# Quartered table splits, a ninth one-hot table for the last two blocks, tables loaded first, and five tiles gathered row by row, in a DLRM tower

## The chip, the cores and the metric

The kernel runs on 1 core of one Trainium2 chip. Its engines are TensorE (PE, with PEld for its weight loads), VectorE (DVE), ScalarE (ACT), GpSimd (POOL) and SyncE (SP, which here only issues DMAs). The metric is device time in microseconds of the whole program, the median of several runs. The profile is of one execution, whose own time is known beside its span.

## The reference

There are 2048 samples. Each has 26 table numbers and a dense row of 128 floats. The tables have 128 columns and 1000, 1250, 12500 or 125000 rows.

```python
e = jnp.stack([tbl_0[ids[:, 0]], ..., tbl_25[ids[:, 25]]], axis=1)     # 2048 x 26 x 128
combined = jnp.concatenate([e, r_dense_x[:, None, :]], axis=1)          # 27 features
interact = jnp.einsum('bfd,bgd->bfg', combined, combined)
z = interact[:, _TRIU_I, _TRIU_J]                                       # 351 products of pairs
h = jnp.concatenate([z, r_dense_x], axis=1)                             # 479
h = jnp.maximum(h @ W_top1 + b_top1, 0.0)                               # 512
h = jnp.maximum(h @ W_top2 + b_top2, 0.0)                               # 256
y = h @ W_top3
```

## The kernel before

The 2048 samples are 16 tiles of 128, and two tiles (t = 0 and 1) make a block, s = 0 to 7. Every engine has its own program, written out in the order in which it runs; semaphores tie them together. There is no scheduler.

**Features come in three ways.** Eight of the tables with 1000 rows (`ONEHOT`, in pairs `LOOKUPS`) lie in SBUF from the start, each split by ACT and DVE into a high part `table_hi` (L840) and a low part `table_lo` (L1020), both of 125 partitions x 8 x 128. For a block, DVE builds a one-hot matrix per table (`build`, eight instructions on L879) and PE multiplies it with the high and the low part (`lookup_part`, L445: 16 matmuls of 256 columns per table and block). The row numbers for this stand in `ids_all`; for the first block PE and ACT spread them over the partitions, for the later ones SP does it by a DMA from a copy in DRAM (`spread_ids`, L337), 125 partitions wide. The other 18 tables are gathered by POOL: one indirect DMA per table and tile (L395), 128 rows each, into `rows`, which has room for two tiles. PE transposes the rows into PSUM (`rows_fill`, L472) in six groups (`GROUPS`), and ACT copies them on into `features` (`drain_rows`). In three of the tiles, (s, t) = (3, 1), (5, 1) and (7, 1), table 21 is not gathered by POOL. SP fetches it with one small DMA per row (`load_rows`, L356 and L360), in batches of 16 whose numbers it first loads into registers.

**What a block does on PE.** For tile 0 the six fills, between them half of layer 1's dense part (L518) and the transposes of the previous tile's products (`z_fill`, L478). ACT makes the high part of these and DVE the low part (`low_z`, L927), and only then PE does the other half of L518 and layer 1 (L524). Then come the 8 gram groups of tile 0 (L501), which alternate with half of the next block's lookups (`gram_beside_lookups`), the fills of tile 1 mixed with layer 2 (L535), the grams of tile 1 with the other half of the lookups. ACT copies each gram group to SBUF (four small copies, `drain_gram`). DVE transposes and packs them (`pack`), and ends layer 3.

**The start.** SP issues the load of `gather_ids`, six loads that bring the numbers again in another order (`ID_RUNS`), the eight tables, 28 pieces of W_top1 (L330), then the spread for block 1, and the other weights. DVE casts the numbers (L1015), PE transposes them, ACT copies them (its first instruction, so its function table is loaded there), and DVE then alternates `split(k)` (L1020) and `build(0, k)` for k = 0 to 7. PE does lookups 0 to 5 as they become ready, the six fills of tile 0, lookups 6 and 7, and then the first gram (L501).

## Time and profile before

| | us |
|---|---|
| median of 3 runs | 396.85 (396.52 to 397.24) |
| profiled execution, own time | 396.85 |
| its span | 395.1 |
| PE matmul busy | 361.6 (92% of the span) |
| PE weight load busy | 345.1 (87%) |
| POOL busy | 281.6 (71%) |
| ACT busy | 247.1 (63%) |
| DVE busy | 208.8 (53%) |

The profiled execution took 1.75 us more than its span. The granted TensorE clock was 1.00 of full speed throughout, that is the upper level of 2.4 GHz. A row of the timeline has the start and the length of an instruction, or of several that follow each other (x8), and in square brackets the idle time of the engine ahead of it and what ended that. The busy share says little here by itself: PE is busy nearly always, and so is POOL when the fixed gap between two gathers is counted with them.

### The profile page before, as it was taken

How to read it: one execution, taken by the hardware profiler on the slowest of the kernel's cores; microseconds unless marked ns; L12 is line 12 of the kernel's file. 1: busy time of each engine (PE TensorE's matmuls, PEld its weight loads, DVE VectorE, ACT ScalarE, POOL GpSimd, SP SyncE). 2: the span in 40 equal slices, each digit the busy share in tenths (PEclk: the TensorE clock that was granted, in tenths of full speed). 3: DMA queues.
4: the chain of work that ended last, by engine and by line, in shares of the span. 5: the costliest groups of instructions: out<-in, count | busy, mean ns of one | idle time of the engine just before them, and what ended most of it. 6: DMA issues, size and time to landing. Idle time of an engine off the chain costs nothing. (4 is left out here: it accounts for less than half of the span.)

```text
span 395.1 us, 9211 instructions
## 1 busy us (share of the span) xinstructions
PE 361.6 (92%) x2910; PEld 345.1 (87%) x2910; DVE 208.8 (53%) x791; ACT 247.1 (63%) x712; POOL 281.6 (71%) x292
## 2 busy tenths in 40 slices
PE   0788798999999999979999999989999999989887
PEld 0667798989998999979998999979999999979785
DVE  5896766444565447453474447463564447540344
ACT  2564666755766576656768467556767557667552
POOL 5877777777777777777777777777777777777400
PEclk9999999999999999999999999999999999999999
DMA  6985522212222221322222221312323222111100
GB/s 158 248 216 146 152 79 56 81 57 72 70 61 78 61 81 49 87 56 62 80 60 79 63 81 53 85 54 62 80 59 79 59 58 60 49 54 56 40 2 1
DMA packets 19849, 30.45 MB, mean 77 GB/s; under 512 B 8612, under 2 KB 12012, under 8 KB 19801
## 3 DMA queue, kind: packets, MB, share of 16 engines
q0 software_dynamic: 9120, 18.70, 17.9%
q1 hardware_dynamic: 10681, 11.17, 10.5%
q8 instruction: 23, 0.38, 0.4%
q14 instruction: 25, 0.20, 0.2%
HBM read 29.80 MB, written 0.05 MB: 76 GB/s over the span
## 5 line engine op out<-in xcount | busy, mean ns | idle before, releaser
L395 POOL DMA_INDIRECT rows<-in_tbl,gather_ids x285 | 280.8, 985 | 89.2 <-issue 86.6
L703 ACT ACTIVATE gram_sb<-gramp 27x104 f32<-27x104 f32 x488 | 121.6, 249 | 72.1 <-PE gramp L501 67.0
L879 DVE TENSOR_SCALAR onehot<-ids_all 125x256 fp32r<-125x256 f16 x512 | 128.0, 311 | 61.0 <-PE lookp L445 57.7
L501 PE MATMUL gramp<-features 128*123 128x104 f32 x992 | 122.7, 269 | 2.5 <-ACT features L703 2.3
L501 PEld LDWEIGHTS gramp<-features 128*123 128x123 f32 x992 | 116.3, 187 | 4.4 <-issue 4.2
L445 PE MATMUL lookp<-onehot,table_hi 125*128 125x256 f32 x512 | 79.3, 297 | 6.1 <-DVE onehot L879 6.0
L445 PE MATMUL lookp<-onehot,table_lo 125*128 125x256 f32 x512 | 75.7, 291 | 0.0
L445 PEld LDWEIGHTS lookp<-onehot,table_hi 125*128 125x128 f32 x512 | 66.8, 193 | 8.4 <-DVE onehot L879 8.4
L445 PEld LDWEIGHTS lookp<-onehot,table_lo 125*128 125x128 f32 x512 | 66.2, 193 | 0.0
L703 ACT ACTIVATE features<-fillp 128x512 f32<-128x512 f32 (+1 forms) x64 | 48.7, 761 | 2.9 <-PE fillp L472 2.1
L890 DVE STREAM_TRANSPOSE gram_sb<-gram_sb 128x832 f32<-128x832 f32 (+2 forms) x18 | 17.1, 948 | 48.5 <-issue 44.6
L472 PE MATMUL fillp<-ident,rows 128*128 128x128 f32 x192 | 31.9, 275 | 6.6 <-DMA rows<-in_tbl,gather_ids 4.2
L703 ACT ACTIVATE features<-lookp 128x512 f32<-128x512 f32 x32 | 26.1, 863 | 16.1 <-PE lookp L445 15.7
L472 PEld LDWEIGHTS fillp<-ident,rows 128*128 128x128 f32 x192 | 23.4, 141 | 11.0 <-ACT scratch L703 4.5
L703 ACT ACTIVATE features<-gramp 128x512 f32<-128x512 f32 (+3 forms) x36 | 25.2, 700 | 8.8 <-PE gramp L472 4.7
L535 PE MATMUL mlpp<-w_sb,h 128*128 128x256 f32 x112 | 28.9, 380 | 0.0
L769 ACT ACTIVATE h<-mlpp,b_sb 128x256 f32<-128x256 f32 x28 | 11.8, 471 | 26.7 <-PE mlpp L524 26.7
L524 PE MATMUL mlpp<-zT_hi,w1z_hi 126*128 126x256 f32 x84 | 24.8, 295 | 0.0
L524 PE MATMUL mlpp<-zT_hi,w1z_lo 126*128 126x256 f32 x84 | 23.5, 279 | 0.0
L524 PE MATMUL mlpp<-zT_lo,w1z_hi 126*128 126x256 f32 x84 | 23.4, 279 | 0.0
L535 PEld LDWEIGHTS mlpp<-w_sb,h 128*128 128x128 f32 x112 | 19.1, 191 | 1.4
L472 PE MATMUL gramp<-ident,rows 128*128 128x128 f32 x109 | 17.3, 275 | 2.7 <-DMA rows<-in_tbl,gather_ids 2.7
(81 smaller groups left out, 234.6 us busy)
## 6 DMA issues: line engine op xcount, KB each, us to landing
rows_by_row<-in_tbl SPq DMA_DIRECT2D x384, 0.5 KB
rows<-in_tbl,gather_ids POOLq DMA_INDIRECT x285, 2.5
ids_all<-ids_dram SPq DMA_DIRECT2D x14, 250.0 KB
features<-in_tbl SPq DMA_DIRECT2D x4, 448.0 KB
rows<-in_r_dense_x SPq DMA_DIRECT2D x16, 64.0 KB
rows<-in_tbl SPq DMA_DIRECT2D x2, 448.0 KB
w_sb<-in_W_top SPq DMA_DIRECT2D x1, 512.0 KB
scratch<-in_tbl SPq DMA_DIRECT2D x1, 448.0 KB
```

The lines of the kernel that those rows point to most:

```text
L395: pool.indirect_dma_start(rows[:, t, SLOTS.index(f), :], None, tables[f], bass.IndirectOffsetOnAxis(ap=gather_ids[:, s * 2 + t, f:f + 1], ...
L445: last = pe.matmul(lookp[g % 2][:, j * SB:(j + 1) * SB], table[:, k, c, :], onehot[:, k % HOTS, c, :], start=(half == 0 and c == 0), stop= ...
L472: last = pe.transpose(fillp[bank][:, j * D:(j + 1) * D], src, ident[:, :])
L501: last = pe.matmul(bank[0:GW, q * 4 * GC:(q + 1) * 4 * GC], quad.rearrange("d j f -> d (j f)")[:, 0:GW], quad[:, :, 0:GC], start=True, sto ...
L524: last = pe.matmul(units(n), w[:, c, n * P:(n + 1) * P], zT[:, c, :], start=False, stop=(c == ZC - 1 and w is w1z_lo), skip_group_check=True)
L535: last = pe.matmul(mlpp[:, 0, t * N2:(t + 1) * N2], h1[:, c, t * P:(t + 1) * P], w2_sb[:, c, :], start=(c == 0), stop=(c == N1 // P - 1))
L703: return act.activation(o, i, ACT.Copy)
L769: last = act.activation(h1[:, n, :], mlpp[:, half, n % 2 * SB:(n % 2 + 1) * SB], ACT.Relu, bias=b1_sb[:, n:n + 1])
L879: last = dve.tensor_scalar(onehot[:, k % HOTS, c, :], ids_all[0:RP, g, j, :], float(c), None, ALU.is_equal)
L890: return dve.transpose(gramsT[:, :, :].rearrange("p g f -> p (g f)")[:, flat], grams[:, :, :].rearrange("p g q -> p (g q)")[:, flat])
```

## The change

- **Quarters.** `split(k)` on DVE makes the low part in four instructions of 256 elements, and not one of 1024. After each it waits for its own semaphore.
- **A ninth table.** Table 20 is also looked up by one-hot, in blocks 6 and 7 only. It is loaded behind the pieces of W_top1, its high part is made by ACT in the middle of block 0's first grams, its low part by DVE ahead of `build(1, 3)`. POOL gathers it for blocks 0 to 5 only. The lookups of nine tables are dealt out between the gram groups in threes of four matmuls instead of twos.
- **Tables first.** The six `ID_RUNS` loads are gone. The numbers are cast from `gather_ids`, and the order of the two tiles, which the ring of feature slots wants swapped in blocks 1, 4 and 7, is made by the spread: two DMAs of 256-byte pieces there, one of 512-byte pieces elsewhere. ACT does a copy of one column at its start. Some of the first memsets and ACT's copies change places. `w3` and `b2` are loaded in block 1 only, into a tile that the third W_top1 part used before, and `h2` lies in a part of `gram_sb`.
- **Five tiles.** SP fetches table 21 row by row for (2, 0), (3, 0), (4, 1), (5, 1) and (7, 0), in 40 batches of 16, three per tile, where there were 24, two per tile. ACT multiplies the row numbers by 512 when it copies them, so that a register holds the byte address.

The core of the diff:

```diff
-    ONEHOT = [f for group in LOOKUPS for f in group]
+    LATE, LATE_FROM = 20, SUPER - 2
+    ONEHOT = [f for group in LOOKUPS for f in group] + [LATE]
-    BY_ROW, BY_ROW_BLOCKS = 21, [3, 5, 7]
+    BY_ROW, BY_ROW_TILES = 21, [(2, 0), (3, 0), (4, 1), (5, 1), (7, 0)]
+    BATCHES = 3
...
+    def filled_of(g, s):
+        return [f for f in GROUPS[g] if not (f == LATE and s >= LATE_FROM)]
...
             sp.dma_start(gather_ids[:, :, :], ids_v).then_inc(gather_ids_loaded, 16)
-            for at, tiles in ID_RUNS:
-                sp.dma_start(ids_raw[:, at, :], ids_v[:, tiles, :]).then_inc(ids_loaded, 16)
...
+            sp.wait_ge(lo_ready, ROWS_PLACES + 1)
+            load_table(NO)
             sp.wait_ge(ids_stored, 16)
...
+                if first_tile(u % RING) == 0:
+                    sp.dma_start(ids_half_of(half), bass.AP(row.tensor, row.offset, [[0, RP], [SB, HALF + half], [1, SB]])).then_inc(ids_spread[half], 16)
+                else:
+                    for t in range(2):
+                        sp.dma_start(ids_half_of(half)[:, :, (1 - t) * P:(2 - t) * P],
+                                     bass.AP(row.tensor, row.offset + t * P, [[0, RP], [SB, HALF + half], [1, P]])).then_inc(ids_spread[half], 16)
...
+                for j, place in enumerate(places):
+                    sp.dma_start(rows_by_row[c + j:c + j + 1, n % 2, :].bitcast(u8),
+                                 by_row_bytes[bass.ds(place, ROW_BYTES)].unsqueeze(0)).then_inc(rows_by_row_loaded[n % 2], 16)
...
-                drain_grams(s, 0, range(GP))
+                drain_grams(s, 0, range(0, 4))
+                if not mlp:
+                    high_table(NO)
+                drain_grams(s, 0, range(4, GP))
+                if not mlp:
+                    act.wait_ge(lo_ready, NT)
...
+            copy(first_copy[:, :], minus_row[:, :])
             act.wait_ge(ids_transposed, 1)
...
+            def split(k):
+                dve.wait_ge(hi_ready, k + 1)
+                for quarter in range(4):
+                    part = slice(quarter * CH // 4, (quarter + 1) * CH // 4)
+                    last = dve.tensor_tensor(table_lo[:, k, part], table_raw[k][:, part], table_hi[:, k, part], ALU.subtract)
+                    if quarter < 3:
+                        last.then_inc(lo_quarter, 1)
+                        dve.wait_ge(lo_quarter, k * 3 + quarter + 1)
+                last.then_inc(lo_ready, 1)
+                dve.wait_ge(lo_ready, k + 1)
```

DVE at the start, before: the memsets of `h`, the cast of the numbers, and then splits and builds in turn.

```order
L1005 MEMSET features 128x128x5
L1011 MEMSET h 128x1024
L1012 MEMSET h 128x512
L1015 CAST features<-features 128x2x8 x9
L1005 MEMSET features 128x128x5
L1020 TENSOR_TENSOR table_lo<-rows,table_hi 125x1024
L879 TENSOR_SCALAR onehot<-ids_all 125x256 x8
```

The same place now (L1016 is the split, L916 the build):

```order
L1068 CAST features<-gather_ids 128x2x8 x10
L1070 MEMSET h 128x1024
L1071 MEMSET head 128x512
L1061 MEMSET features 128x128x5 x2
L1016 TENSOR_TENSOR table_lo<-rows,table_hi 125x256 x4
L916 TENSOR_SCALAR onehot<-ids_all 125x256 x8
```

The cast stands ahead of the memsets, there are ten columns to cast and not nine, and each split is four instructions.

SP between the last piece of W_top1 and the second spread, before (L337 is the spread):

```order
L330 DMA h<-in_W_top 1x512
L337 DMA ids_all<-ids_dram 125x1024
L340 DMA w1d<-in_W_top 128x512
L341 DMA w_sb<-in_W_top 128x4x256
L342 DMA w_rows<-in_W_top 128x256
L343 DMA b_sb<-in_b_top 128x4x1
L345 DMA b_rows<-in_b_top 128x256
L337 DMA ids_all<-ids_dram 125x1024
```

And now (L331 and L332 load the ninth table, L360 is the spread of block 1):

```order
L347 DMA head<-in_W_top 1x512
L331 DMA features<-in_tbl 112x1024
L332 DMA features<-in_tbl 13x1024
L360 DMA ids_all<-ids_dram 125x4x128 x2
L364 DMA w1d<-in_W_top 128x512
L365 DMA w_sb<-in_W_top 128x4x256
L366 DMA b_sb<-in_b_top 128x4x1
L360 DMA ids_all<-ids_dram 125x5x128 x2
```

The ninth table goes ahead of the first spread, and two weight loads leave this place.

PE beside the grams of the second tile of block 5, where block 6 is looked up, before (L501 gram, L445 lookup):

```order
L501 MATMUL gramp<-features 123x104 x8
L445 MATMUL lookp<-onehot,table_hi 128x256 x8
L501 MATMUL gramp<-features 123x104 x4
L445 MATMUL lookp<-onehot,table_lo 128x256 x8
L501 MATMUL gramp<-features 123x104 x4
L445 MATMUL lookp<-onehot,table_hi 128x256 x8
```

The same place now (L532 gram, L476 lookup):

```order
L532 MATMUL gramp<-features 123x104 x8
L476 MATMUL lookp<-onehot,table_hi 128x256 x8
L476 MATMUL lookp<-onehot,table_lo 128x256 x4
L532 MATMUL gramp<-features 123x104 x4
L476 MATMUL lookp<-onehot,table_lo 128x256 x4
L476 MATMUL lookp<-onehot,table_hi 128x256 x8
L532 MATMUL gramp<-features 123x104 x4
```

Twelve matmuls of the lookups stand between two gram groups where eight did, and in all there are 16 more in this stretch and 16 more in the same stretch of block 6.

## Rows read from the trace of the kernel before

**Rows 1.** Page, parts 1 and 2: busy us; GB/s in 40 slices.

```profile
PE 361.6 (92%) x2910; PEld 345.1 (87%) x2910; DVE 208.8 (53%) x791; ACT 247.1 (63%) x712; POOL 281.6 (71%) x292
...
GB/s 158 248 216 146 152 79 56 81 57 72 70 61 78 61 81 49 87 56 62 80 60 79 63 81 53 85 54 62 80 59 79 59 58 60 49 54 56 40 2 1
```

**Rows 2.** Source view of L472, idle time before the transposes (us, times).

```profile
  DMA rows<-in_tbl,gather_ids: 6.9, 10
```

**Rows 3.** Part 5 of the page: count, busy us, mean ns, idle before.

```profile
L395 POOL DMA_INDIRECT rows<-in_tbl,gather_ids x285 | 280.8, 985 | 89.2 <-issue 86.6
```

**Rows 4.** Timeline of PE, block 7: start us, us, engine, line, operation.

```profile
349.09 0.49 PE L478 MATMUL gramp<-ident,scratch 128*126 128x128 f32 x3
...
352.00 1.03 PE L518 MATMUL mlpp<-scratch,w1d 128*128 128x256 f32 x4
```

**Rows 5.** Timeline of PE, block 6, the same place.

```profile
304.35 0.49 PE L478 MATMUL gramp<-ident,scratch 128*126 128x128 f32 x3
...
306.71 1.13 PE L518 MATMUL mlpp<-scratch,w1d 128*128 128x256 f32 x4 [0.41 <-DVE zT_lo L927]
```

**Rows 6.** Timeline of PE, block 3, the same place.

```profile
168.42 0.49 PE L478 MATMUL gramp<-ident,scratch 128*126 128x128 f32 x3
...
171.92 1.03 PE L518 MATMUL mlpp<-scratch,w1d 128*128 128x256 f32 x4
```

**Rows 7.** Timeline of PE, end of block 5: lookup, then transposes.

```profile
300.18 1.20 PE L445 MATMUL lookp<-onehot,table_hi 125*128 125x256 f32 x8
301.21 1.13 PE L445 MATMUL lookp<-onehot,table_lo 125*128 125x256 f32 x8
302.17 0.60 PE L472 MATMUL fillp<-ident,rows 128*128 128x128 f32 x4
```

**Rows 8.** Timeline of all engines, the first 44 us.

```profile
1.19 3.06 SPq L310 DMA_DIRECT2D features<-in_ids  x6
...
4.23 1.10 POOL L395 DMA_INDIRECT rows<-in_tbl,gather_ids  x1 [2.60 <-DMA gather_ids<-in_ids]
...
5.77 0.87 DVE L1015 CAST features<-features 128x16 f16<-128x16 int32 x9
...
7.26 1.28 ACT L703 ACT_TABLE_LOAD   x1 [7.26 <-PE mlpp L679]
...
10.58 1.04 ACT L703 ACTIVATE table_hi<-rows 125x1024 fp32r<-125x1024 f32 x1
...
11.66 1.22 DVE L1020 TENSOR_TENSOR table_lo<-rows,table_hi 125x1024 fp32r<-125x1024 f32 x1 [3.67 <-ACT table_hi L703]
...
12.80 1.95 DVE L879 TENSOR_SCALAR onehot<-ids_all 125x256 fp32r<-125x256 f16 x8
...
15.26 1.56 POOL L395 DMA_INDIRECT rows<-in_tbl,gather_ids  x1 [0.30 <-issue]
...
34.03 0.26 SPq L337 DMA_DIRECT2D ids_all<-ids_dram  x1
...
34.68 1.95 DVE L879 TENSOR_SCALAR onehot<-ids_all 125x256 fp32r<-125x256 f16 x8
...
40.62 1.94 PE L501 MATMUL gramp<-features 128*123 128x104 f32 x16 [0.78 <-ACT features L703]
...
41.96 0.49 DVE L871 TENSOR_SCALAR ids_all<-ids_all,minus_row 125x1024 f16<-125x1024 f16 x1 [5.33 <-DMA ids_all<-ids_dram]
...
43.63 0.74 PE L445 MATMUL lookp<-onehot,table_hi 125*128 125x256 f32 x4 [1.07 <-DVE onehot L879]
```

**Rows 9.** DVE groups by shape: busy us, mean ns.

```profile
L964 DVE TENSOR_TENSOR h<-fillp,b_rows 128x256 f32<-128x256 f32 x2 | 0.8, 424 | 3.7 <-PE fillp L578 3.7
```

**Rows 10.** Table of waits: us in total, times, longest.

```profile
ACT gram_sb L703 <- PE gramp L501: 67.0, 91, 2.3
```

**Rows 11.** Timeline of the SyncE queue.

```profile
54.94 14.70 SPq L360 DMA_DIRECT2D rows_by_row<-in_tbl  x32
```

**Rows 12.** Source view of L356: ns min/median/max of the register load.

```profile
L356 SPq TENSOR_LOAD <-row_ids x24: 1213/1240/1282, 53.5 to 306.7; - x24
```

More of the change, by code:

```diff
@@ L65, in dlrm_tower @@
     PARTS = [[0, 1, 2], [3], [4], [5]]
+    def filled_of(g, s):
+        return [f for f in GROUPS[g] if not (f == LATE and s >= LATE_FROM)]
     def gathers_of(s, t, part):
-        return [f for g in PARTS[part] for f in GROUPS[g] if f != NF and not by_row(s, t, f)]
+        return [f for g in PARTS[part] for f in filled_of(g, s) if f != NF and not by_row(s, t, f)]
     def gathers_until(s, t, part):
@@ L81, in dlrm_tower, with hots_of, hot, groups_of @@
     NL = len(LOOKUPS)
-    AT = [sum(len(x) for x in LOOKUPS[:g]) for g in range(NL)]
+    LOOKUPS = LOOKUPS + [[LATE]]
+    AT = [sum(len(x) for x in LOOKUPS[:g]) for g in range(NL + 1)]
     HOTS = 2
     HALF = NO // 2
+    def hots_of(s):
+        return NO + (s >= LATE_FROM)
+    def hot(s, k):
+        return sum(hots_of(u) for u in range(s)) + k
+    def groups_of(s):
+        return NL + (s >= LATE_FROM)
+    def pair(s, g):
+        return sum(groups_of(u) for u in range(s)) + g
     assert AT[NL // 2] == HALF
@@ L114, in dlrm_tower @@
     assert QG * 4 * GC <= 512
-    assert sorted(ONEHOT + SLOTS) == list(range(F)) and all(tables[f].shape[0] == ROWS for f in ONEHOT)
+    assert sorted(ONEHOT[:NO] + SLOTS) == list(range(F)) and all(tables[f].shape[0] == ROWS for f in ONEHOT)
     ROWT = [[("rows", t, g) for g in range(len(GROUPS))] for t in range(2)]
@@ L269, in ids_half_of, with spreads_until @@
         def ids_half_of(half):
-            return ids_all[0:RP, half * NL // 2:(half + 1) * NL // 2].rearrange("p g j c -> p (g j) c")
+            return ids_all[0:RP, half * HALF:(half + 1) * HALF + half]
+        def spreads_until(s):
+            return sum(1 + first_tile(u % RING) for u in range(1, s + 1))
         def last_tile(s, t):
@@ L288, in wait_drained @@
             eng.wait_ge(bank_drained[bank], count)
-        ID_RUNS = []
-        for phase in range(RING):
-            for t in range(2):
-                count = len(range(phase, SUPER, RING))
-                at, tile = 2 * phase + t, 2 * phase + (t if first_tile(phase) == 0 else 1 - t)
-                stop = 2 * RING * (count - 1) + 1
-                ID_RUNS.append((slice(at, at + stop, 2 * RING), slice(tile, tile + stop, 2 * RING)))
         def run_of(fs):
@@ L363, in _ @@
+            batches = iter(range(len(BY_ROW_TILES) * (P // ROW_BATCH)))
+            by_row_bytes = tables[BY_ROW].rearrange("v d -> (v d)").bitcast(u8)
             sp.wait_ge(row_ids_ready, 1)
@@ L374, in _ @@
             sp.wait_ge(out_stored, 16)
-        WEIGHTS = 5 * 16
+        WEIGHTS = 3 * 16
         @block.gpsimd
@@ L817, in superblock @@
                     drain_grams(s, 1, range(6, GP))
-                    drain_lookup(s + 1, after, 3)
+                    for g in range(3, groups_of(s + 1)):
+                        drain_lookup(s + 1, after, g)
                 else:
@@ L987, in superblock @@
                 build(s + 1, 2)
+                if not mlp:
+                    split(NO)
                 build(s + 1, 3)
@@ L994, in superblock @@
                     layer3(s - 1)
-                build(s + 1, 6)
-                build(s + 1, 7)
+                for k in range(6, hots_of(s + 1)):
+                    build(s + 1, k)
                 pack(s, 1)
```

193 lines of the change are left out of this document (102 added, 91 removed).

## The prediction

> **What bounds the kernel now.** I read the busy times first, then who waited for whom, then the timeline of PE at the places where it waits, then the first 44 us.
>
> PE does matmuls for 361.6 of 395.1 us [rows 1], so 33.5 us of the span are open, and most of that is the start. POOL is the second candidate: 285 gathers of 0.985 us with 0.305 us between two (86.6 over 284) are 1.29 us each, and they run from 4.23 us to the end of tile 15's without a wait for a buffer [rows 3, 8]. PE does wait for them, 6.9 us in ten places [rows 2], all where the last fills of a block's tile 0 stand. So it looks as if a faster POOL gave 6.9 us back. The timeline says no. Behind these fills stands the second half of L518, which needs `zT_lo`: PE transposes z, ACT copies, DVE subtracts. In block 6 the transposes start at 304.35 and L518 at 306.71, 2.36 us later, after 0.41 us of waiting for `zT_lo` [rows 5]. That is the floor of the stretch. In block 7 it is 352.00 - 349.09 = 2.91 [rows 4], in block 3 171.92 - 168.42 = 3.50 [rows 6]. Only what exceeds the floor is due to the gathers: 0.55, 1.14, and by the same reading 0.53 in block 5, 0.07 in block 2, and nothing in blocks 4 and 6. The sum is 2.3 us, not 6.9.
>
> At the start, DVE paces PE: a split of 1.22 us and a build of 1.95 us per table, from 11.66 to 34.68 + 1.95 = 36.63 us; PE's first gram is at 40.62. After it PE has nothing to look up, because the row numbers of block 1 land only at 41.96 (DVE had waited 5.33 us for them). They were issued at 34.03. PE waits 1.07 us for the first half of that one-hot matrix [rows 8] and about 0.3 for the second, so earlier numbers are worth 1.3 us at most.
>
> **Ninth table: +3.7 us.** A lookup of a table for one block is 8 matmuls with the high part, 1.03 us to the next start (301.21 - 300.18), and as many with the low part; the pair that stands last takes 1.99 us, one between grams about 2.06 [rows 7]. Two blocks: 4.1 us. Four transposes go; four in a row take 0.60 us and three 0.49 [rows 4, 7], so each is worth 0.11: -0.4. PE has no hole in which this would lie: between the grams of blocks 5 and 6 it is busy throughout. One-hot matrices come in time: a build is 1.95 us [rows 8], and PE needs a new one per 3 us (a lookup at 2.06 and 1.3 gram groups of about 0.8). Bounds +3.5 to +4.3. What POOL saves, 4 gathers or 5.2 us, is on the other side of the ledger, next.
>
> **Fewer gathers: -2.0 us.** Up to and with tile (7, 0) POOL had 15 x 18 - 2 = 268 gathers and now has 270 - 5 - 3 = 262, so the last of them is 6 x 1.29 = 7.7 us earlier; up to (3, 0) it is two, 2.6 us, against an excess of 1.14 there. The excess of 2.3 us therefore goes. What is late next is the floor, and in blocks 6 and 7 it rises: a fifth drain of lookups (about half of a pair's) stands on ACT ahead of the row drains on which the copy of z waits, and the gram copies are done later against the last lookup. I take +0.3 for the two. So -2.0, between -2.3 and -1.0.
>
> **The start: -0.3 us.** The tables are issued 3.06 us earlier (the six loads are gone). The cast can start when `gather_ids` is there, at 4.2 (POOL's first gather) and not 5.77. From the cast's end (6.64) to the first split (11.66) there were 5.02 us; the table load of 1.28 us leaves this path, and so do the two small copies ahead of ACT's copy at 10.58, about 1.3 [rows 8]. The first split is then at 5.1 + 5.0 - 2.6 = 7.5 at the earliest; DVE's own memsets, now behind the cast, make it about 7.9. I use 7.9, upper bound 8.8.
> Quarters: an instruction of 256 elements took 0.424 us [rows 9], one of 1024 took 1.22, so each pays its fixed part of 0.16 anew. With 0.03 us for the wait on its own semaphore (as from the build's end, 14.75, to the next split) four are 1.82 us, and since the build no longer starts 0.08 before the split's end, a table takes 3.79 us where it took 3.12. Eight: 7.9 + 30.3 = 38.2 for the last build, against 36.63. PE's fills lie between lookups 5 and 6 and cover most of it: lookup 5 ends 0.3 later, and the last build's first half is there when PE gets to it. First gram at about 40.9. With 8.8 it would be 41.8.
> But that end isn't what decides. PE's first lookup for block 1 needs the numbers plus 0.49 + 1.0 + a little, 1.6 us, while with the gram's 1.7 us in front it could start at 42.6. The numbers' path: everything before them begins 3.1 us earlier, then the ninth table, 512 KB, is ahead of them, and they come in 256-byte pieces. In the second and third slice of the page (9.9 to 29.6 us) the DMA engines moved 248 and 216 GB/s, three to four times what they did later [rows 1], so bytes count: 512 KB at these rates are 2.1 to 2.4 us. The smaller pieces I put at 0 to 1.6, as if the 250 KB took between the same time (1 to 1.2 us at these rates) and somewhat more than twice that. I take 41.96 - 3.1 + 2.1 + 0.7 = 41.7, i.e. -0.3. If they are early, the gain ends at -1.3 less the 0.3 of the gram: -1.0. If they come at 43.5: +1.5.
> A row at hand says why bytes are not all: these numbers took 7.9 us from issue to landing although DVE waited for nothing else [rows 8]. "DMA: Bandwidth & Descriptors" of the Trainium skill (Why a DMA increments its semaphore by 16 and not by 1) has a DMA split over the largest number of engines up to 16 that divides its outer dimension, the lowest-numbered first. With 125 partitions that would be five, and the W_top1 pieces of 23, 19 and 17 rows would all lie on the first. The trace agrees as far as it goes (it has no view by DMA engine). By that page the spread waits for one crowded engine, and the ninth table puts 32 KB on it, at a sixteenth of 248 GB/s again 2.1 us: the sum stays.
>
> **Costs at nothing.** ACT's high part of the ninth table (1.04) lies in the waits between gram groups (67.0 us in 91 places, 0.74 each [rows 10]), and PE may run one group ahead. Its split on DVE (1.8) stands where DVE is two builds ahead; `build(1, 3)` ends near 54.4 and is needed at 55.1. Cover gone, each costs up to 1 us. The later `w3`, `b2`, the waits of `pack` and `layer3` are on things that DVE itself did earlier. SyncE: 32 rows with one further register load take 14.70 us, so a row is (14.70 - 1.24)/32 = 0.42 and a batch of 16 with its load 8.0 [rows 11, 12]. Three would be 23.9 and 0.7 for dense and spread, against a tile's 22.4 (half of 349.09 - 304.35, a block [rows 4, 5]). The new rows need no multiplication by the register, which I count as 0.06 to 0.08 of the 0.42; then 21 to 22, and it fits.
>
> **Sum.** +3.7 - 2.0 - 0.3 = +1.4 us on the span of 395.1, which is 396.5; the execution had 1.75 us around its span and was at 396.85, the median of the runs. So 398.25, I say 398.2.
>
> **Rivals.**
> - *The floor isn't one* (ends faster). Between the z transposes and L518 PE gets back all that it waited for gathers, because ACT's drains, fed earlier, let `zT_lo` come earlier: -6.9 + 3.7 - 0.3 = -3.5, 393.3. It decides if the floor falls under 2.36 by more than 0.4 per block. For it: it is the largest wait of PE on anything. Against: ACT copies z ahead of the groups that were late.
> - *No change.* The numbers of block 1 come early, blocks 6 and 7 lose nothing to ACT: +3.7 - 2.3 - 1.0 = +0.4, 397.2. For it: the tables ahead of W_top1 are through 3 us sooner, and nothing but the ninth table is new.
> - *A quarter is blocked by a gather.* If DVE had to wait for POOL at quarter boundaries, a split would be up to 0.95 longer, the last build at 38.2 + 7.6 = 45.8, and PE's first gram some 6 us later: 404. Against: no split in the trace is longer than 1.22 though gathers run at their starts. The gather that meets a split takes 1.56, not 0.95 [rows 8], and gets shorter with quarters; POOL is ahead anyway.
> "SBUF — State Buffer" of the Trainium skill (SBUF: two separate sides) has one pair of ports for both engines, held for a whole instruction by whichever starts first; that speaks against cutting a split in four, as each cut lets POOL in first. The trace shows one direction of it, the longer gather.
> - *SyncE is late.* If a row stays at 0.42, a tile's batches take 24.6 us against 22.4; ten tiles on, SP is about 20 us behind, and tile (5, 1), whose last two batches are issued in the step of (6, 0), waits: up to +8, 406.
>
> **How the numbers follow.** Forecast 0.55 (397.0 to 399.8 by itself), no change 0.18, floor isn't one 0.15, blocked quarters 0.07, late SyncE 0.05. The nearer halves of the rivals on both sides belong in the range: 394.8 to 401.0. A measurement of this kernel tells 0.2% (0.8 us) from no change. Slower by more than that: most of the forecast (0.42) and the last two rivals, 0.54. Faster: 0.15 and some of the early-numbers case, 0.21. The same: 0.25.
>
> **What would show it.** Right: PE's busy time up by about 3.7; no wait of PE for gathers, but its waits for `zT_lo` up in blocks 2 to 7 and still 2.3 to 2.5 us from z transposes to L518; quarters of 0.42 with 0.03 between; the first gram near 40.9; the numbers of block 1 at 41 to 43; POOL at its end near 361. Wrong: that stretch under 2.0 us; the first gram before 39 or after 42; a quarter over 0.6; PE waiting for `rows_by_row`.

## The result, and the profile after

The changed kernel takes 412.68 us (median of 4 runs, 412.15 to 413.63); the kernel before took 396.71 in the same series. The ratio is 1.040, with a 95% interval of 1.038 to 1.043: 16 us slower where 1.4 us were forecast, and outside the range. The profiled execution was at 412.15 us with a span of 410.4, against 395.1 before, so 15.3 us of span are to be found.

Parts 1 and 2 of the page after answer to [rows 1]:

```profile
PE 369.7 (90%) x2938; PEld 351.4 (86%) x2938; DVE 222.2 (54%) x836; ACT 248.1 (60%) x716; POOL 273.6 (67%) x286
...
PE   2858889999999999699999999999299999999886
...
PEclk9999999999999999989999999999799999999999
```

PE's busy time rose by 8.1 us, which leaves 7.2 for idle time. Two digits stand out: a 6 in slice 17 and a 2 in slice 29, with a lower granted clock in slices 18 and 29. The table of waits (total us, times, longest) names them. The wait for gathers of [rows 2] is gone altogether; at its head stands a wait for SyncE's rows that was not there before:

```profile
PE gramp L503 <- DMA rows_by_row<-in_tbl: 11.0, 2, 7.6
PE lookp L476 <- DVE onehot L916: 8.4, 10, 2.1
...
PE mlpp L549 <- DVE zT_lo L967: 3.8, 6, 0.6
```

Now a stage by stage comparison. The start of the z transposes of each half of a block in PE's timeline (the places of [rows 4 to 6]) can be set against the kernel before. The first gram is 1.18 us later, block 1 by 0.14, blocks 2 and 3 by 0.05 and 0.16. Block 4 is 3.16 later, block 5 still 3.18; tile (5, 1) is 11.67 later, block 6 13.99, block 7 15.99, the end 15.3. So there are two steps of 3.0 and 8.5 us, and what comes after tile (5, 1) is the ninth table. PE's timeline at the two steps:

```profile
168.58 0.49 PE L509 MATMUL gramp<-ident,scratch 128*126 128x128 f32 x3
...
172.84 0.30 PE L503 MATMUL gramp<-ident,rows_by_row 128*128 128x128 f32 x1 [3.44 <-DMA rows_by_row<-in_tbl]
...
173.37 1.91 PE L549 MATMUL mlpp<-scratch,w1d 128*128 128x256 f32 x4
...
287.40 1.03 PE L566 MATMUL mlpp<-w_sb,h 128*128 128x256 f32 x4
296.02 0.45 PE L503 MATMUL gramp<-ident,rows_by_row 128*128 128x128 f32 x1 [7.60 <-DMA rows_by_row<-in_tbl]
...
296.90 1.92 PE L566 MATMUL mlpp<-w_sb,h 128*128 128x256 f32 x4
```

The first is tile (3, 0), the second tile (5, 1). What follows each wait is slow too: four matmuls of L549 took 1.91 us where [rows 6] has 1.03, and the four of L566 1.92 against 1.03 just before the wait. The windows view of these stretches has the granted clock in the column behind the five engines (then DMA share, GB/s):

```profile
172.80:175.00 2.20, 2.16 (x9) 1.89 (x9) 2.13 (x10) 1.07 (x2) 1.59 (x3) 0.60 0.24 61
175.00:177.00 2.00, 2.00 (x12) 1.92 (x11) 0.33 (x2) 0.00 (x0) 1.70 (x2) 0.59 0.31 75
177.00:181.00 4.00, 4.00 (x38) 4.00 (x37) 0.00 (x0) 1.61 (x4) 3.01 (x4) 1.00 0.21 50
...
296.00:298.00 2.00, 1.98 (x7) 1.82 (x8) 0.00 (x0) 1.05 (x2) 1.13 (x2) 0.50 0.17 40
298.00:300.00 2.00, 2.00 (x11) 1.71 (x11) 0.00 (x0) 0.49 (x1) 0.94 (x1) 0.62 0.16 36
```

After PE had stood for 3.44 and 7.60 us it got the lower level, 1.2 GHz (0.50), for part of the next 4 us, and then the full 2.4 GHz again. In the second case the clock had fallen during the wait already (0.78 on average from 288.4 to 296.0). These two waits cost more than their length.

Why are the rows late? The timeline of the SyncE queue, where L327 is the dense tile that opens a tile's step and L360 the two pieces of the spread of row numbers. The part up to 184.52 bears on tile (3, 0), the part from 257.90 on tile (5, 1):

```profile
138.18 0.37 SPq L327 DMA_DIRECT2D rows<-in_r_dense_x  x1
141.70 1.01 SPq L360 DMA_DIRECT2D ids_all<-ids_dram  x2
144.09 18.04 SPq L383 DMA_DIRECT2D rows_by_row<-in_tbl  x48
162.18 0.37 SPq L327 DMA_DIRECT2D rows<-in_r_dense_x  x1
162.60 1.51 SPq L360 DMA_DIRECT2D ids_all<-ids_dram  x2
165.49 18.98 SPq L383 DMA_DIRECT2D rows_by_row<-in_tbl  x48
184.52 0.37 SPq L327 DMA_DIRECT2D rows<-in_r_dense_x  x1
...
257.90 18.12 SPq L383 DMA_DIRECT2D rows_by_row<-in_tbl  x48
276.08 0.37 SPq L327 DMA_DIRECT2D rows<-in_r_dense_x  x1
280.15 1.05 SPq L360 DMA_DIRECT2D ids_all<-ids_dram  x2
```

48 rows contain two more register loads of 1.24 us, so a row is (18.04 - 2.48)/48 = 0.32 us: cheaper than [rows 11], as forecast. The steps follow each other without a gap. One in which SyncE waits for nothing takes 20.6 us (255.45 to 276.08), this one 22.3, and the first of a block 24.0 (138.18 to 162.18), because there the spread has to wait for a one-hot matrix of VectorE, 3.1 us until 141.70, and the rows wait behind it in the queue. With two tiles in a block that is 22.3 on average, so SyncE just keeps PE's rate.

But three batches of 16 rows are issued in a step, and tile (3, 0) is the second tile of the list: its batches are numbers 8 to 15, and number 15 is the first of the sixth step, that of (3, 1), which began at 162.18. With dense tile, spread and register load ahead, its rows were issued from 165.49 to 170.6 (16 x 0.32). PE was at the fill at 169.4 and got the row at 172.84. Tile (5, 1) has batches 24 to 31, and the last two are issued in the step of (6, 0). That step began at 276.08, waited ahead of its spread until 280.15, and issued its rows from 282.62 on; PE was at the fill at 288.4. Tile (5, 0), whose drained features allow this step, was through at 265.1, but SyncE was busy with the rows of the step before until 276.0.

The last row landed about 2 us after its issue, so to be in time the rows behind 165.49 had 169.4 - 2.2 - 165.5 = 1.7 us, 0.11 us each. Neither 0.42 nor 0.32 does that. The waits for the one-hot matrix have a part in it: as an estimate from these rows, without the 3.1 us at 141.70 the rows of (3, 0) would have been 0.3 us late and not 3.4, and without the 3.7 us at 280.15 those of (5, 1) still about 4. No run puts the rows ahead of the spread.

### The profile page after: what moved, and what is told of

It reads as the page before. It is cut to its first block and busy times, and to the rows that moved or that the text cites. A ratio compares the mean times of both kernels' runs of the same rounds, so it can differ in the third digit from the quotient of the medians.

```text
span 410.4 us, 9493 instructions
## 1 busy us (share of the span) xinstructions
PE 369.7 (90%) x2938; PEld 351.4 (86%) x2938; DVE 222.2 (54%) x836; ACT 248.1 (60%) x716; POOL 273.6 (67%) x286
## 5 line engine op out<-in xcount | busy, mean ns | idle before, releaser
L426 POOL DMA_INDIRECT rows<-in_tbl,gather_ids x279 | 272.8, 978 | 94.1 <-issue 83.9
L916 DVE TENSOR_SCALAR onehot<-ids_all 125x256 fp32r<-125x256 f16 x528 | 135.0, 317 | 62.2 <-PE lookp L476 53.3
L532 PE MATMUL gramp<-features 128*123 128x104 f32 x992 | 122.8, 269 | 2.4 <-ACT features L735 2.3
L532 PEld LDWEIGHTS gramp<-features 128*123 128x123 f32 x992 | 116.6, 188 | 4.2 <-issue 4.0
L476 PE MATMUL lookp<-onehot,table_hi 125*128 125x256 f32 x528 | 82.6, 297 | 8.5 <-DVE onehot L916 8.4
L476 PEld LDWEIGHTS lookp<-onehot,table_hi 125*128 125x128 f32 x528 | 69.2, 193 | 11.7 <-DVE onehot L916 11.3
L476 PE MATMUL lookp<-onehot,table_lo 125*128 125x256 f32 x528 | 78.6, 291 | 0.0
L476 PEld LDWEIGHTS lookp<-onehot,table_lo 125*128 125x128 f32 x528 | 68.5, 192 | 0.0
L735 ACT ACTIVATE features<-lookp 128x512 f32<-128x512 f32 (+1 forms) x34 | 27.0, 845 | 20.5 <-PE lookp L476 20.1
L566 PE MATMUL mlpp<-w_sb,h 128*128 128x256 f32 x112 | 29.8, 390 | 0.0
L566 PEld LDWEIGHTS mlpp<-w_sb,h 128*128 128x128 f32 x112 | 19.6, 196 | 1.6
L549 PE MATMUL mlpp<-scratch,w1d 128*128 128x256 f32 x56 | 15.9, 409 | 3.8 <-DVE zT_lo L967 3.8
```

What stands on the lines that cost most here:

```text
L426: pool.indirect_dma_start(rows[:, t, SLOTS.index(f), :], None, tables[f], bass.IndirectOffsetOnAxis(ap=gather_ids[:, s * 2 + t, f:f + 1], ...
L476: last = pe.matmul(lookp[bank][:, j * SB:(j + 1) * SB], table[:, k, c, :], onehot[:, hot(s, k) % HOTS, c, :], start=(half == 0 and c == 0) ...
L532: last = pe.matmul(bank[0:GW, q * 4 * GC:(q + 1) * 4 * GC], quad.rearrange("d j f -> d (j f)")[:, 0:GW], quad[:, :, 0:GC], start=True, sto ...
L549: pe.matmul(units(n), w1d[:, n * P:(n + 1) * P], denseT[:, phase, :], start=(n % 2 == 0), stop=False, skip_group_check=True)
L566: last = pe.matmul(mlpp[:, 0, t * N2:(t + 1) * N2], h1[:, c, t * P:(t + 1) * P], w2_sb[:, c, :], start=(c == 0), stop=(c == N1 // P - 1))
L735: return act.activation(o, i, ACT.Copy)
```

## The experiments

The kernel before, run beside them, was at 396.7 to 396.9 us (395.7 to 397.8) each time.

### Two tiles moved in the list

```diff
-    BY_ROW, BY_ROW_TILES = 21, [(2, 0), (3, 0), (4, 1), (5, 1), (7, 0)]
+    BY_ROW, BY_ROW_TILES = 21, [(2, 0), (3, 1), (4, 1), (6, 0), (7, 0)]
```

> The changed kernel with two of the five tiles moved to others that are due half a block or more later: (3, 0) becomes (3, 1) and (5, 1) becomes (6, 0). SyncE issues the same 640 row DMAs in the same steps. Theory A (due time): PE waited 3.44 and 7.60 us because the last batches for (3, 0) and (5, 1) stand in a step that begins too late, and ran at the lower clock level after both waits. Then both waits and the low clock go: 398.0 us (397.3 to 399.2), PE busy near 365.5. Rival B (load): the many small DMAs as such, or SyncE's occupancy, hold PE up; then another tile's rows or the dense tile are late and the time stays above 405. Rival C (clock): the clock falls for another reason than the waits; then the waits go but mean clock stays at 0.98 to 0.99, about 401.

Measured: 399.5 us (398.5 to 400.7), ratio 1.0072 [1.005, 1.009]. No wait for SyncE's rows is left, and 13.2 us are back. This is the whole of the miss but for 1.3 us. PE's timeline in blocks 3 and 6:

```profile
168.89 0.49 PE L509 MATMUL gramp<-ident,scratch 128*126 128x128 f32 x3
...
171.26 1.13 PE L549 MATMUL mlpp<-scratch,w1d 128*128 128x256 f32 x4 [0.63 <-DVE zT_lo L967]
...
305.34 0.55 PE L509 MATMUL gramp<-ident,scratch 128*126 128x128 f32 x3 [0.28 <-DVE scratch L935]
...
306.05 0.27 PE L503 MATMUL gramp<-ident,rows_by_row 128*128 128x128 f32 x1
...
307.44 1.13 PE L549 MATMUL mlpp<-scratch,w1d 128*128 128x256 f32 x4 [0.64 <-DVE zT_lo L967]
```

In block 3 it is now 2.37 us from the z transposes to L549, where [rows 6] had 3.50, and the end of that stretch waits for `zT_lo`. The floor of 2.36 us is confirmed to 0.01 us there, and in all blocks up to 5. In blocks 6 and 7 the distance is 2.10 us, but there PE waits 0.28 us for VectorE right ahead of the z transposes; the kernels that don't look the ninth table up have 2.37 in these blocks too.

From the z transposes in tile (3, 0) to those in tile (3, 1) this kernel takes 27.5 us and the changed one 31.5: 4.0 us for a wait that delayed L549 by 173.37 - 168.58 - 2.37 = 2.4. The other 1.6 us go with the lower clock. For the second wait it is 9.0 us for 7.6: 1.4 more.

### One of the two moved

```diff
-    BY_ROW, BY_ROW_TILES = 21, [(2, 0), (3, 0), (4, 1), (5, 1), (7, 0)]
+    BY_ROW, BY_ROW_TILES = 21, [(2, 0), (3, 0), (4, 1), (6, 0), (7, 0)]
```

> The changed kernel with only one of the two late tiles moved: (6,0) is gathered by SyncE instead of (5,1); (3,0) stays. Theory: the price of a late row is the wait plus the time in which PE then runs at the lower clock. The wait at tile (3,0), 3.44 us, stays and shifted block 4's z transposes by 3.16 against the kernel before; with both tiles moved they were at -0.56. So 399.5 + 3.7 = 403.2 (402.4 to 404.2), with the shift between the transposes of blocks 3 and 4 alone. Rival A: SyncE, without the tile (5,1), still isn't through in time for (6,0) in block 7, since its queue began 3.4 us late: a second wait, 406 and more. Rival B: part of the 3.4 is given back later, because GpSimd, which is paced by PE's freeing of buffers, gets ahead: 401 to 402.

Measured: 403.15 us (400.4 to 404.2), ratio 1.0138 [1.010, 1.018]. The table of waits has one such wait, as long as in the changed kernel:

```profile
PE gramp L503 <- DMA rows_by_row<-in_tbl: 3.4, 1, 3.4
```

By the medians the wait in tile (3, 0) costs 3.65 us and the one in tile (5, 1) 9.5; the stretches of the timelines gave 4.0 and 9.0. The two costs are separate. The profiled execution, at 404.24 the longest of the four, was also 1.5 us behind in block 1, so its span isn't used for the sum.

### Four batches in a step

```diff
-    BATCHES = 3
+    BATCHES = 4
```

> The changed kernel with its own five tiles, (3, 0) and (5, 1) among them, but four batches of 16 rows per step and not three. A step then takes about 25.3 us of SyncE against a tile's 22.4, so SyncE falls behind from step to step, yet batch 15 is issued near 158 us and batch 31 near 257 us. Theory A (due time of the last batches): no wait for rows, 398.0 us as e1. Rival B (SyncE's rate): with steps longer than a tile things get worse, dense tiles, spreads or rows come late: above 405, at least as much as the 412.7 of the changed kernel.

Measured: 427.03 us (426.5 to 428.5), ratio 1.077 [1.073, 1.081]. With four batches every tile's rows are asked for in time and nothing waits for them, but the queue then has more work than time. SyncE's queue, then the table of waits:

```profile
219.97 0.37 SPq L327 DMA_DIRECT2D rows<-in_r_dense_x  x1
...
222.10 25.10 SPq L383 DMA_DIRECT2D rows_by_row<-in_tbl  x64
247.25 0.37 SPq L327 DMA_DIRECT2D rows<-in_r_dense_x  x1
```
```profile
PE fillp L503 <- DMA rows<-in_r_dense_x: 22.9, 6, 7.7
...
DVE ids_all L910 <- DMA ids_all<-ids_dram: 17.3, 5, 6.0
```

A step is 27.3 us against a tile's 22.4, and the dense tiles and row numbers behind the rows come late. That is the capacity: three batches just fit, four do not. So with the same three batches in every step it is the list that has to change.

### No rows from SyncE

```diff
-    BY_ROW, BY_ROW_TILES = 21, [(2, 0), (3, 1), (4, 1), (6, 0), (7, 0)]
+    BY_ROW, BY_ROW_TILES = 21, []
```

> The kernel that took 399.5 (moved tiles) with no tile's rows from SyncE: GpSimd gathers table 21 in all 16 tiles, so it has 5 gathers or 6.5 us more, spread over the run, and SyncE issues 640 row copies fewer. Theory: without a ninth table's 4 gathers and these 5 GpSimd would be behind again; with the four tables' gathers of blocks 6 and 7 gone it is 2.6 us behind at tile (3,0), 3.9 at (5,1), against slack that the traces show only as no wait. PE's waits for gathers come back in blocks 3 to 5 by 0.5 to 1.5 us in all: 400.5 (399.8 to 401.5). Rival A: GpSimd's slack is larger than that, SyncE's rows buy nothing: 399.5 within 0.8. Rival B: the row copies cost the others something (they share the DMA engines with the gathers), and without them it is faster: under 398.7.

Measured: 399.52 us (399.3 to 399.7), ratio 1.0070 [1.005, 1.009]. That is Rival A: GpSimd had the slack for these five gathers. Its waits for gathers:

```profile
PE fillp L503 <- DMA rows<-in_tbl,gather_ids: 1.0, 2, 0.6
...
PE gramp L503 <- DMA rows<-in_tbl,gather_ids: 0.8, 1, 0.8
```

1.8 us in all, which doesn't reach the end in a measurable way. The 640 row copies of SyncE bring nothing here, in a list that is in time; in one that isn't, they cost 13 us.

### No ninth table

```diff
-    LATE, LATE_FROM = 20, SUPER - 2
+    LATE, LATE_FROM = 20, SUPER
```

The table is still loaded and split (with the tiles moved as above), but no block looks it up.

> The kernel of e1 in which the ninth table is loaded and split as before but never looked up: POOL gathers table 20 for blocks 6 and 7 too. Theory A (PE bounds blocks 5 and 6): the two extra lookups cost what the sum said, so this is 3.7 us faster than e1: 394.3. Rival B (POOL's four gathers were needed): PE waits for gathers in block 7 and the difference is under 1.5 us.

Measured: 395.4 us (394.9 to 397.1, 10 runs), ratio 0.9969 [0.9953, 0.9984]. So by the medians the lookups of the ninth table cost 399.5 - 395.4 = 4.1 us, where the forecast had 3.7. The profiles can tell where: from the z transposes of block 5 to the end, in which all these lookups stand, it is 397.4 - 258.36 = 139.04 us with them and 393.3 - 257.92 = 135.38 without, a difference of 3.66. The rest of the 4.1 is from before, where the two kernels look up the same tables. PE's busy time is 364.7 instead of 367.8. And though GpSimd has the four gathers back, PE still waits for none of them.

### Whole splits in the changed kernel

```diff
-                for quarter in range(4):
...
+                last = dve.tensor_tensor(table_lo[:, k], table_raw[k], table_hi[:, k], ALU.subtract)
```

VectorE's wait for the end of its split, which the kernel before doesn't have, stays in behind it. The tiles are moved as above.

> The kernel of e1 with each split in one instruction again. Theory A (the numbers of block 1 pace PE at the start, not the splits): the last build ends some 5 us earlier, the first gram 3 to 4 us earlier, but the numbers still land near 42, so PE gains at most 1 us: 397.0 against 398.0 of e1 (interval of the difference -1.5 to 0). Rival B (the splits pace PE): the first gram's gain of 3 to 4 us is kept to the end: 394 to 395. Rival C (POOL gains from quarters): gathers take 0.6 us longer at each of nine splits and PE waits for them again: not faster than e1, 398 to 400.

Measured: 402.37 us (401.6 to 404.1), ratio 1.013 [1.010, 1.016]: 2.9 us slower than with quarters, where a gain of up to 1.5 was expected. GpSimd and PE in this kernel:

```profile
21.04 1.89 POOL L426 DMA_INDIRECT rows<-in_tbl,gather_ids  x1 [0.30 <-issue]
...
33.14 0.52 PE L503 MATMUL fillp<-ident,rows 128*128 128x128 f32 x3 [2.34 <-DMA rows<-in_tbl,gather_ids]
38.61 0.88 PE L503 MATMUL gramp<-ident,rows 128*128 128x128 f32 x3 [4.95 <-DMA rows<-in_tbl,gather_ids]
```

The last build ends at 34.6, 3.8 us earlier than with quarters, and it is no use: the gather that meets a split takes 1.89 us, tile (0, 0)'s rows are late, and the first gram comes at 47.0 instead of 40.9. PE's granted clock is 0.50 from 36 to 44 us, behind these waits. With the tables moved ahead, and with the wait behind the split in both, quarters pay. A whole split without that wait, as the kernel before has it (its gathers take 1.56 us), was not run with the new start.

### Quarters in the kernel before

```diff
-                dve.tensor_tensor(table_lo[:, k], table_raw[k], table_hi[:, k], ALU.subtract).then_inc(lo_ready, 1)
+                for quarter in range(4):
...
+                last.then_inc(lo_ready, 1)
+                dve.wait_ge(lo_ready, k + 1)
```

> The kernel before, with each table's low part made in four quarters with a wait between, and nothing else. My theory: in the changed kernel a quarter took 0.42 us and a build 2.15 instead of 1.95, so a table's period on VectorE goes from 3.12 to about 4.0, and the last of the eight builds would end near 36.6 + 8 x 0.75 = 42.6 (starting where it starts before). PE's first gram goes from 40.62 to 43.5 to 44.5. PE waits for block 1's numbers now until 43.6, so of these 3 to 4 us some 1 is hidden; and the gathers at splits are 1.1 instead of 1.56, which makes tiles 0 and 1 earlier by some 3 us in all on GpSimd, but PE doesn't wait for them there. I expect + 2 to + 3: 399.2. Rival: the gathers are the better half; then the time is the same within 0.8 us of 396.9. Rival: the longer build is from the ninth table or the lines of the new start and not from the quarters; then a build stays at 1.95 and the last one ends at 41.5.

Measured: 400.79 us (399.3 to 401.3), ratio 1.0106 [1.009, 1.013]. VectorE's last table and PE's first gram:

```profile
41.69 2.15 DVE L880 TENSOR_SCALAR onehot<-ids_all 125x256 fp32r<-125x256 f16 x8
...
46.38 0.86 PE L502 MATMUL gramp<-features 128*123 128x104 f32 x6 [0.80 <-ACT features L704]
```

The last build ends at 43.84, not 42.6, and the first gram at 46.38 is 5.8 us later than in [rows 8]; the median is 3.9 us higher. In the kernel before, the quarters with their last wait lose. The forecast was low by 1.6 us, and most of that stands beside the clock: the profiled execution, the only one of the four with a mean granted clock of 1.00, took 399.32 us, and the three at 0.987 took 400.4 to 401.3. The run shows too that the longer build (2.15 us for 1.95) comes with the quarters' code and not with the new start; since whole splits with a wait behind them have 2.15 as well, what the two have in common is the wait and not the quarters.

### Without VectorE's wait for its fourth quarter

First the base for it. It has the moved tiles, issues the row numbers of block 1 after the 13th piece of W_top1, and neither loads nor splits nor looks up the ninth table (its row numbers are still cast and spread). The edit for the early numbers:

```diff
+            for i, (c, at, row, n) in enumerate(W1Z_RUNS):
+                if i == EARLY:
+                    sp.wait_ge(ids_stored, 16)
+                    spread_ids(1, 0)
```

> The kernel that took 395.4 (moved tiles; no lookups of a ninth table) with the ninth table's load, cast and split left out too, and the numbers of block 1 issued early. Theory: the ninth table's split (1.7 us of VectorE) lay beside other work and is worth nothing; the early numbers are worth 1.3 to 1.6: 394.0 (393.4 to 394.6), which beats both kernels. Rival: the load of the ninth table delayed everything else by its 512 KB as well (2.1 us at 248 GB/s) and the split stood on the path of a one-hot matrix: down to 392.5. Rival: numbers early bring nothing, 395.4.

Measured: 394.81 us (394.4 to 395.0), ratio 0.9950 [0.993, 0.997]. A gain of 0.6 us on 395.4, less than the 1.3 to 1.6 expected, and it is the sum of two things: the early numbers, and the missing load and split of the ninth table. Then one line less:

```diff
                 last.then_inc(lo_ready, 1)
-                dve.wait_ge(lo_ready, k + 1)
```

> The kernel that took 394.8 (no ninth table, early numbers, moved tiles) with one line gone: VectorE's wait for its own fourth quarter before it begins the one-hot matrix. In the kernel before, which has no such wait, a build of eight took 1.95 us and started 0.08 before the split's end; in every kernel with the wait it takes 2.15 and starts 0.03 after. Theory: the wait, not the quarters, is what makes the build longer, as it lets a gather in ahead of the first of the eight. Then a table's period falls from 4.02 to about 3.72, the last build ends 2.2 to 2.4 us earlier, and the end with it less what the numbers take: 392.8 (392.2 to 393.6). Rival A: the build's 2.15 come from the quarters or from what GpSimd does at that time; only the 0.1 of the wait goes: 394.2. Rival B: gathers are held up longer instead, tile 0's rows are late and PE waits for them: 395 and more.

Measured: 393.29 us (392.7 to 394.4), ratio 0.9920 [0.990, 0.994]: the fastest of all, 3.5 us under the kernel before. The timelines of GpSimd and VectorE:

```profile
18.82 0.94 POOL L426 DMA_INDIRECT rows<-in_tbl,gather_ids  x1 [0.30 <-issue]
...
20.12 1.95 DVE L912 TENSOR_SCALAR onehot<-ids_all 125x256 fp32r<-125x256 f16 x8
...
23.88 1.95 DVE L912 TENSOR_SCALAR onehot<-ids_all 125x256 fp32r<-125x256 f16 x8
```

The build is back at 1.95 and a table's period is 3.76 us instead of 4.02. The gathers are shorter as well, 0.94 to 0.96 where the changed kernel has 1.08. Three of them with their gaps of 0.30 take 3.76 us too: the two engines run in step. Rival B of the expectation had the gathers longer instead. That the step is what keeps them apart is argued from these rows and not shown by a run of its own; the last run below lacks the same wait and falls into another step.

### Halves instead of quarters

```diff
-                for quarter in range(4):
+                for quarter in range(2):
...
```

> The kernel that took 394.8 with a split in two halves instead of four quarters. A half is 0.16 + 0.53 = 0.69 us, so a split is about 1.40 and a table's period 3.6 instead of 4.02: the last build would end at 7.2 + 8 x 3.6 = 36.0 instead of 39.2. With whole splits the gathers that met one took 1.89 us and PE waited 7.6 us for tile 0's rows; with quarters 1.08 and no wait. Theory: with halves such a gather takes 1.35, two in three tables' periods are held up, tile 0's last gather lands about 1 us later than with quarters and PE waits for it no more than 1 us: 393.0 (392.3 to 394.0). Rival: the rows are late by more than that, the wait of PE is 2 us and more and the clock falls behind it: 395 to 398.

Measured: 394.16 us (393.3 to 394.2), ratio 0.9928 [0.991, 0.995]. Its waits and the gather that meets a half:

```profile
PE fillp L503 <- DMA rows<-in_tbl,gather_ids: 3.4, 6, 1.4
PE gramp L503 <- DMA rows<-in_tbl,gather_ids: 3.3, 4, 1.0
```
```profile
21.64 1.36 POOL L426 DMA_INDIRECT rows<-in_tbl,gather_ids  x1 [0.30 <-issue]
```

The gather took the expected 1.35 us and the first gram came 1.9 us earlier than with quarters, but GpSimd is then behind in later blocks too: 6.7 us of small waits for gathers. Part of them stands where PE would wait for `zT_lo` anyway, a wait that falls from 4.2 to 1.6 us. In the profile the lead over quarters is 1.4 us at block 1 and 0.6 at the end, and 0.65 in the medians. What the start gives, the later blocks half take back. The wait behind the split is in this kernel too, so halves without it are untested.

### The numbers early, and the change with all three mends

The first is the kernel with the moved tiles and the early numbers alone.

> The changed kernel with the two moved tiles (3,1) and (6,0) as the one that took 399.5, and one edit: SyncE issues the row numbers of block 1 after the 13th piece of W_top1 instead of after all 28 and the ninth table. Theory: DMAs are served in their order, and the numbers (landed 42.16, PE's first lookup of block 1 at 44.19 after waiting 1.33 us) come before 40. Then the first lookup follows the gram of the tables at about 42.6 to 43, and 1.3 to 1.6 us come off: 398.0 (397.6 to 398.6). Rival A: the pieces behind it, W_top1's rest and the ninth table, are what is late then, so something of block 0 or the build of table 9 waits: no gain, 399.5 or more. Rival B: what paces PE there is VectorE, which has its own work for the first half of the one-hot matrix; then the wait stays though the numbers land early, a gain under 0.4.

Measured: 399.09 us (398.2 to 400.5), ratio 1.0066 [1.004, 1.009]. The numbers are there when VectorE is through, since it waits for nothing before L912 at 39.28 (it waited 2.89 us in the changed kernel). PE's first lookup of block 1 follows at 43.80 without a wait, so Rival B's wait is not there. The gain of 0.4 us in the medians can't be told from none, though. In the profiles it is 0.9 us at block 1, in an execution in which PE had a lower clock from 32 to 36 us, against one of the kernel with the moved tiles that had it from 23 to 27. What the early numbers are worth is left open between the two.

```profile
39.28 0.49 DVE L912 TENSOR_SCALAR ids_all<-ids_all,minus_row 125x1024 f16<-125x1024 f16 x1
...
32.00:42.00 10.00, 8.73 (x60) 8.23 (x58) 9.52 (x33) 5.53 (x10) 7.70 (x8) 0.83 0.48 132
```

Then the same kernel without the last wait; the ninth table is in.

> The changed kernel with its three faults mended and nothing else: the moved tiles, the early numbers, and no wait of VectorE for its own fourth quarter. The ninth table is in and looked up. Theory: the mends add up. Without the last wait 1.5 us came off the kernel without a ninth table (394.8 to 393.3), so 399.1 - 1.5 = 397.6 (396.9 to 398.3), i.e. the whole change, mended, is worth nothing against 396.9 within 0.8 or a little, and all of the distance to 393.3 is the ninth table. The builds are 1.95, the table period 3.76, and the gathers 0.94 to 0.96. Rival: with the ninth table's lookups in blocks 6 and 7 and its split at the start an earlier start is used up by another wait: 399.

Measured: 396.63 us (396.0 to 397.5, 10 runs), ratio 0.9995 [0.998, 1.001].

```profile
20.37 2.07 DVE L918 TENSOR_SCALAR onehot<-ids_all 125x256 fp32r<-125x256 f16 x8
```

The change with its tiles in time, its numbers early and the wait gone takes as long as the kernel before. The distance to the same kernel without the ninth table, 396.63 - 393.29 = 3.3 us, stands beside the 4.1 measured before; from the z transposes of block 5 to the end the two profiles differ by 3.62.

The time came out 1.0 us faster than expected, though the step of the two engines was not the expected one. The builds took 2.07 us and not 1.95, every third gather 1.02 to 1.03, and a table's period was 3.83 us and not 3.76. By the medians the last wait is worth 2.5 us here and 1.5 without a ninth table. A part of the 2.5 stands beside the clock. Of the six executions with the wait, three had a mean granted clock of 0.991 to 0.996 and took 398.2 to 398.6 us, and three had 0.987 and took 399.6 to 400.5. All ten without it had 0.999 or 1.00. Against the first three the wait is worth 1.5 to 2.0.

## Why the prediction was wrong

- **SyncE: the step that failed.** "Then 21 to 22, and it fits" compares a rate with a rate, and stands under "Costs at nothing". The rate held: 20.6 us of SyncE's own work in a step, against 22.4. What failed is that "it fits" stood for "in time". The rival on SyncE did name the place, "tile (5, 1), whose last two batches are issued in the step of (6, 0)", but made it late only if a row stayed at 0.42 us. It is late at 0.32 as well, as the step begins only when the rows of the step before are issued and PE wants its own rows one tile on. The other late tile, (3, 0), was not looked at. Numbering the batches against the steps would have shown both: 13.2 us, by the run with two tiles moved. The "0.7 for dense and spread" was short as well, since in the first step of a block the spread waits 3 to 4 us for a one-hot matrix with the rows behind it.
- **The clock behind a wait** was in no term: 1.6 and 1.4 us for the two.
- **Ninth table.** +3.7 forecast; 4.1 by the medians and 3.7 by the profiles, within its bounds.
- **Fewer gathers.** -2.0 forecast, -1.8 by the profiles: with the tiles moved the distance to the kernel before goes from +0.46 us in block 1 to -0.54 in block 5, and from there to the end the kernel without the lookups takes 0.8 less than the kernel before. The reading by a floor held. The +0.3 for blocks 6 and 7 did not come there: PE waits 0.28 us for VectorE ahead of the z transposes, and the distance behind them is shorter by as much. But the cause named, fewer gathers, is only one of two. The kernel before with quarters has as many gathers as before, and the stretch is 2.37 to 2.38 us in all seven blocks. Its gathers at the splits take 1.08 us and not 1.56, so its 26th gather begins at 37.37 us and not at 40.90, and its PE is 3.9 us later. In the changed kernel the 26th begins at 38.21, 2.7 us earlier than before, for an excess of 1.14 in block 3. The prediction says that these gathers get shorter, and gives it no term. With no rows from SyncE a single excess is left, 2.88 us in block 5. How the 1.8 us divide between the two causes stays open.
- **The start.** The timeline after, to be read against [rows 8]:

```profile
7.21 1.74 DVE L1016 TENSOR_TENSOR table_lo<-rows,table_hi 125x256 fp32r<-125x256 f32 x4
8.98 2.15 DVE L916 TENSOR_SCALAR onehot<-ids_all 125x256 fp32r<-125x256 f16 x8
...
19.36 1.08 POOL L426 DMA_INDIRECT rows<-in_tbl,gather_ids  x1 [0.30 <-issue]
...
37.13 2.14 DVE L916 TENSOR_SCALAR onehot<-ids_all 125x256 fp32r<-125x256 f16 x8
...
41.80 1.94 PE L532 MATMUL gramp<-features 128*123 128x104 f32 x16 [0.78 <-ACT features L735]
...
42.16 0.49 DVE L910 TENSOR_SCALAR ids_all<-ids_all,minus_row 125x1024 f16<-125x1024 f16 x1 [2.89 <-DMA ids_all<-ids_dram]
```

  The first split was at 7.21 (7.9 forecast), four quarters with their waits 1.80 (1.82), the numbers at 42.16 (41.7). The build was taken at 1.95 and took 2.15, so the period was 4.02 and not 3.79, the last build ended at 39.3 and not 38.2, and the first gram came at 41.8 and not 40.9. At block 1 the sum is +0.14 for -0.3. The term that was mis-sized is the build. In the profiles of the kernels with a wait behind the split it is mostly 2.14 to 2.17 us, but 2.03 in two of them (the tiles moved, with and without the ninth lookups), where the first gram came at 40.9 and 41.0; with halves the two values alternate. Without that wait it is 1.95 and 2.07. So it hangs on the wait, but not on it alone: the changed kernel and the one with two tiles moved have the same code at the start, and 2.15 and 2.03. That the way in which the instructions of VectorE and GpSimd meet makes the difference is likely and not shown.
- **Blocked quarters.** No quarter was held up by the 0.95 us of that rival (four took 1.74 to 1.86). A gather that meets VectorE's piece took 1.89 us with a whole split and a wait behind it (1.56 without the wait, in the kernel before), 1.36 with halves and 1.02 to 1.09 with quarters. The Trainium skill, "SBUF — State Buffer" (SBUF: two separate sides), has the shared ports held for a whole instruction by the engine that is first; the lengths of the gathers agree so far as they grow with VectorE's piece. The loss that the page's rule would bring to VectorE at each cut did not come, but the 0.2 us per build may be of this kind.

Without the late rows the changed kernel is at 399.5 us: in the forecast's own range (397.0 to 399.8), 1.3 above it. By its profile, 0.8 of this are the start (+0.46 at block 1 for -0.3, in an execution with a lower clock in the start) and 0.2 the gathers; 0.3 is what the median lies above the profiled execution.

## What to carry to other kernels

Work that is dealt out in equal portions over steps has a rate and a due time, and a rate that fits says nothing on the second: number the portions, see in which step the last one of each consumer falls and when that step will begin, with all that waits ahead of it in the same queue, and set this against the consumer's place in the trace. A wait of the bounding engine is worth what would remain without it (here the floor of `zT_lo`), and a long one can cost on top what the engine loses at a lower clock behind it, 1.4 and 1.6 us here. And of an engine's wait for its own last result ask who needs it, since a line that looked like 0.03 us was worth 1.5 to 2.5. Last, look at the mean clock of every execution before a difference of 1 or 2 us between two medians is given to the code.

## What the runs showed of the hardware

- After waits of 3.44 and 7.60 us PE ran at a granted clock of 0.50 to 0.62 for about 4 us, and then at 1.00; delays of 2.4 and 7.6 us so cost 4.0 and 9.0.
- The clock also fell at the start without a long wait, and not in every execution. In the profile with the early numbers PE did matmuls for 2.40 to 2.42 of every 4 us from 16 to 32 us, and then had 0.57 from 32 to 36. The changed kernel's had the same busy time from 20 to 32 us and kept 1.00. In the two kernels without VectorE's last wait all 14 executions had a mean of 0.999 or 1.00.
- A build of eight instructions on VectorE took 1.95 or 2.15 us, with 2.03 and 2.07 between, and a gather 0.94 us alone and 1.02 to 1.89 beside VectorE's subtractions, the more the longer these were and with a wait behind them; the same code gave different lengths in different profiles.
- A row copy whose address is in a register costs SyncE 0.32 us and a register load 1.24, so 48 rows and their loads are 19 to 20 us of a tile's 22.4.
